# Operand rows of two quads side by side, bias additions on GpSimd, and a table of ranks in the planner

**Trace summary.** The page is one execution under the profiler, slowest core; times in us unless marked ns, Lnnn a source line. Parts: engine busy times, 40 slices in busy tenths (PEclk is TensorE's granted clock), DMA queues, the critical chain, the costliest instruction groups (busy, mean ns, idle before and its releaser), DMA issues. The chain is left out here.

```text
span 669.3 us, 16204 instructions; the slowest of 8 cores (656.1 to 669.3 us)
## 1 busy us (share of the span) xinstructions
PE 586.8 (88%) x6380; PEld 278.7 (42%) x6380; DVE 509.8 (76%) x1030; ACT 467.6 (70%) x639; POOL 137.5 (21%) x291
## 2 busy tenths in 40 slices
PE   6897868898988999999999998898989889899882
PEld 4453443333353644445534444533336443443321
DVE  6774978799967667597889699699888859899104
ACT  3946537585766697967687874778776858768990
POOL 2711500072400250000110063270000213000000
PEclk9998988698998899999999999999899979999996
DMA  4479299300378040048000105953039110000000
GB/s 100 89 149 143 69 178 149 150 3 1 78 132 138 1 128 22 2 68 131 2 2 1 52 1 152 194 108 100 2 45 132 33 50 2 1 2 9 2 2 8
DMA packets 16962, 44.05 MB, mean 66 GB/s; under 512 B 946, under 2 KB 6068, under 8 KB 16758
## 3 DMA queue, kind: packets, MB, share of 16 engines
q1 hardware_dynamic: 16856, 43.00, 32.9%
q0 software_dynamic: 32, 0.02, 0.0%
HBM read 27.67 MB, written 15.04 MB: 64 GB/s over the span
## 5 line engine op out<-in xcount | busy, mean ns | idle before, releaser
L1601 DVE TENSOR_REDUCE part_max<-work 128x1 f32<-128x512 f32 x576 | 358.6, 682 | 64.8 <-PE work L1307 63.7
L1437 ACT ACTIVATE probs<-work 128x1024 f32<-128x1024 f32 (+2 forms) x344 | 332.6, 1022 | 79.7 <-PE work L1225 73.8
L1244 PE MATMUL out_bank<-probs,vx 128*9 128x256 f32 (+2 forms) x2752 | 189.5, 389 | 7.0 <-issue 5.8
L1307 PE MATMUL work<-kx,qx 51*128 51x512 bf16 (+5 forms) x928 | 160.3, 330 | 7.5 <-DVE part_max L1601 4.0
L1225 PE MATMUL work<-qx,kx 51*128 51x256 bf16 (+3 forms) x1312 | 122.9, 280 | 21.2 <-ACT probs L1437 9.3
L1307 PEld LDWEIGHTS work<-kx,qx 51*128 51x128 bf16 (+1 forms) x928 | 47.0, 94 | 113.4 <-issue 69.5
L1244 PEld LDWEIGHTS out_bank<-probs,vx 128*9 128x9 f32 (+1 forms) x2752 | 58.9, 90 | 84.0 <-issue 44.3
L1225 PEld LDWEIGHTS work<-qx,kx 51*128 51x128 bf16 (+3 forms) x1312 | 52.7, 97 | 84.0 <-ACT probs L1437 27.7
L1813 POOL CAST max_part<-neg_max 128x8 bf16<-128x8 f32 x40 | 8.1, 203 | 277.2 <-DVE neg_max L1615 232.3
L1453 ACT CAST qx<-work 3x512 bf16<-3x512 f32 x80 | 45.8, 573 | 22.9 <-PE work L1346 21.6
L1826 POOL TENSOR_TENSOR rstd<-var_eps,half_neg 128x2 f32<-128x2 f32 x16 | 11.7, 729 | 137.6 <-DVE var_eps L1688 137.6
(11 more groups left out here) (142 smaller groups left out, 512.1 us busy)
## 6 DMA issues: line engine op xcount, KB each, us to landing
kx<-k_parts SPq DMA_DIRECT2D x12, 1200.8 KB
k_parts<-k_part SPq DMA_DIRECT2D x6, 1200.8 KB, 8.0
ctx_n<-in_ctxT_dram SPq DMA_DIRECT2D x6, 800.5 KB, 7.3
k_parts<-k_part SPq DMA_DIRECT2D x6, 800.5 KB, 8.2
k_parts<-k_part SPq DMA_DIRECT2D x6, 400.2 KB, 9.3
w_rest<-in_w_rest_dram SPq DMA_DIRECT2D x2, 930.0 KB, 24.5
phi<-in_mask_dram SPq DMA_DIRECT2D x2, 800.5 KB, 6.7
ctx_n<-in_ctx_dram SPq DMA_DIRECT2D x2, 768.0 KB
```

The source lines that it names most:

```text
L1244: last = nc.tensor.matmul(out_bank[HEAD_SUMS * h4:HEAD_SUMS * h4 + VW, seen], vx[k, j.b][0:m, tl, 4 * quad + h4, :], probs[0:m, slot, a, p ...
L1307: return nc.tensor.matmul(o_, qx[j.b][half, pair, 128 * i:128 * i + 128], kx[k, j.b][half, pair, at:at + n], start=start, stop=stop, tile_ ...
L1437: nc.scalar.activation(prob, score, ACT.Exp).then_inc(probs_ready.sem, 1)
L1601: nc.vector.tensor_reduce(part_max[:, slot - 2, h4, i, c:c + 1], s[:], AX_X, ALU.max).then_inc(free, 1)
```

**Timings so far.**

- Time, median of 3 runs: 670.32 us (668.36 to 676.19)
- The profiled execution: 671.34 us
- Its span, slowest core (the others): 669.3 us (656.1 to 664.5)
- TensorE matmul busy: 586.8 us, 88%
- VectorE busy: 509.8 us, 76%
- ScalarE busy: 467.6 us, 70%
- GpSimd busy: 137.5 us, 21%
- Mean granted TensorE clock, this core: 0.951

**Reference program.**

```python
def mha(q_in, kv_in):                      # 16 heads, 8 features each, exact float32 softmax
    Q = (q_in @ wq + bq); K = (kv_in @ wk + bk); V = (kv_in @ wv + bv)
    probs = softmax(einsum('bhqd,bhkd->bhqk', Q, K) / sqrt(8))
    return einsum('bhqk,bhkd->bhqd', probs, V) @ wo + bo
# block 0: x = ln(x + mha(x, x)); x = ln(x + mha(x, ctx)); x = ln(x + relu(x @ w1 + b1) @ w2 + b2)
# block 1: x += causal mha(ln(x)); x += mha(ln(x), ctx); x += relu(ln(x) @ W1 + b1) @ W2 + b2
# block 2: x = ln(x + masked mha(x, ctx) + bo)
# block 3: elu(x) and elu(ctx) in linear attention, then ln(x + attn)
```

**Change tried.** Three things. (1) The rows of two quads are made together: the projection weights' columns are turned into an order in which the features of quads 2z lie on partitions 0 to 63 and those of quads 2z+1 on 64 to 127, and each half goes through its own 64 rows of the array into its own bank. Weights and biases are put into that order on the chip: for p = 0 by ScalarE at the start, for the others by GpSimd. (2) The output biases of attentions 0, 1 and 4 and of both feed-forward layers are added to the residual by GpSimd beforehand, in new tasks "bop" and "bff"; VectorE's second addition goes. (3) The planner's constants are changed, and a table adds a rank of its own for some tasks, by attention and batch. Core of the diff:

```diff
-    if t[0] in ("mx", "mxt", "st"):
+    if t[0] in ("mx", "mxt", "st", "qr", "kr"):
         return [t + (0,), t + (1,)]
-    if t[0] in ("mt", "qr", "kr", "kproj", "vproj", "qproj", "tsu0", "tsu1", "tat", "op", "tX", "tT", "f0", "f1", "ff", "kv", "la"):
+    if t[0] in ("mt", "kproj", "vproj", "qproj", "tsu0", "tsu1", "tat", "op", "tX", "tT", "f0", "f1", "ff", "kv", "la"):
...
-    return ROW_TILES if t[0] in ("mx", "mxt", "st") else COLUMN_TILES if t[0] in ("mt", "pv") else WHOLE
+    return ROW_TILES if t[0] in ("mx", "mxt", "st", "qr", "kr") else COLUMN_TILES if t[0] in ("mt", "pv") else WHOLE
...
-        return [("pe", 0.655, 0.82), ("act", 0.59, 0.69)]
+        return [("pe", 0.655, 0.82), ("act", 1.18, 1.28)]
     if name == "kr":
-        return [("pe", 0.655, 0.82), ("dve", 0.66, 0.75)]
+        return [("pe", 0.655, 0.82), ("dve", 1.32, 1.41)]
...
-NEARLY = 0.32
-
-
-
-U_MX = 2
-
-U_ST = 4
-
-U_PV = 5
+NEARLY = 0.12
+
+
+
+U_MX = 1.0
+
+U_ST = 5.0
+
+U_PV = 5.5
...
-SELF_LEAD = 1
-
-CLOSING = 2.2
-
-LATER = 0
-
-LATER1 = 1
-
-KEYS_FIRST = -6
-
-BANK_APART = 0.1
+SELF_LEAD = 3.0
+
+CLOSING = 6.2
+
+LATER = 2.0
+
+LATER1 = 2.5
+
+KEYS_FIRST = -7.5
+
+BANK_APART = 0.25
...
-BATCH_LEAD = 0.5
-
-MX_BACK = 1
-
-HELD_RANK = -4
+BATCH_LEAD = 0.0
+
+MX_BACK = -2.5
+
+HELD_RANK = -9.0
...
+RANK_OF = {
+    ('f0', 1, 0): -7.5, ('f0', 1, 1): -4,
+    ('f1', 1, 0): -1, ('f1', 1, 1): -6.5, ('f1', 3, 0): 3.0, ('f1', 3, 1): 2,
+    ('ff', 1, 0): -1.5, ('ff', 1, 1): -8, ('ff', 3, 1): 1.0,
+    ('kproj', 1, 0): -2.5, ('kproj', 1, 1): 2.5, ('kproj', 4, 0): 0.5,
+    ('ksplit', 0, 0): 1.5, ('ksplit', 0, 1): -2, ('ksplit', 2, 1): -0.5,
+    ('lnA', 4, 0): 1,
+    ('mt', 2, 1): -4, ('mt', 3, 0): 6, ('mt', 3, 1): -3, ('mt', 4, 1): 5,
+    ('mx', 0, 1): -5.5, ('mx', 1, 0): 1, ('mx', 1, 1): -1, ('mx', 3, 0): 2, ('mx', 3, 1): 2.5, ('mx', 4, 0): 2.5, ('mx', 4, 1): -1.5,
...
+    own = RANK_OF.get((name, j.p, j.b), 0)
     if j == Job(0, 0):
-        return URGENCY.get(name, 0) - FIRST_LEAD
+        return URGENCY.get(name, 0) - FIRST_LEAD + own
     later = (LATER if j == Job(0, 1) else 0) + (LATER1 if j == Job(1, 1) else 0)
     if name == "kproj" and j == FIRST_CROSS:
-        return KEYS_FIRST
+        return KEYS_FIRST + own
     if name in ("kproj", "vproj") and (kind(j) == SELF or j.p == 1):
-        return (0 if kind(j) == SELF else 1) + later
+        return (0 if kind(j) == SELF else 1) + later + own
     lead = (BATCH_LEAD if j.b == 0 else 0) + (SELF_LEAD if kind(j) == SELF else 0)
-    return URGENCY.get(name, 0) - lead + later
+    return URGENCY.get(name, 0) - lead + later + own
...
-            for quad in range(NQUAD):
-                add("kr", j, quad, after=made + ([("begun", ("kr", j, quad - 1))] if quad else []))
+            for z in range(NQUAD // 2):
+                add("kr", j, z, after=made + ([("begun", ("kr", j, z - 1))] if z else []))
...
+        if j.p in BIASED_OP:
+            add("bop", j, after=[] if j.p == 0 else [("nlA" if j.p == 1 else "ff", before(j))])
+        if j.p in HAS_FF:
+            add("bff", j, after=[("nlA" if j.p == 1 else "lnA", j)])
         for name in finish_tasks(j.p):
-            last = add(name, j, after=[last] + ([("kv", j)] if name == "la" else []))
+            own = {"la": [("kv", j)], "op": [("bop", j)] if j.p in BIASED_OP else [], "ff": [("bff", j)]}
+            last = add(name, j, after=[last] + own.get(name, []))
...
+        fold_bf = sb("fold_bf", [128, HALF], BF16)
...
-        pick_q = sb("pick_q", [128, NPAIR, 3, 2, HALF], BF16)
-        pick_k = sb("pick_k", [128, NPAIR, 3, 2, HALF], BF16)
+        pick_q = sb("pick_q", [128, NPAIR // 2, 3, 2, HALF], BF16)
+        pick_k = sb("pick_k", [128, NPAIR // 2, 3, 2, HALF], BF16)
+        turn = sb("turn", [128, 128])
+        turned = {("q", p): sb(f"wq_turned{p}", [128, D]) for p in range(len(KIND))}
+        turned.update({("k", p): sb(f"wk_turned{p}", [128, D]) for p in range(len(KIND)) if KIND[p] == SELF})
...
+        def by_half(w):
+
+            return w.rearrange("k (d z u f) -> k u (d z) f", z=2, u=2, f=4)
+
+        def in_half_order(w):
+
+            return w[:].rearrange("k (u e f) -> k u e f", u=2, f=4)
...
                 elif name in ("qr", "kr"):
-                    quad = task[2]
+                    z = task[2]
                     if name == "qr":
                         pe.wait_ge(q_split.sem, q_split.at((j, "part2")))
                         pick, src = pick_q, q_part
                     else:
                         pe.wait_ge(k_split[k].sem, k_split[k].at((j, "part2", 0)))
                         pick, src = pick_k, k_part[k]
+                    for f in fills:
+                        ring.wait_free(pe, f)
                     for x in range(2):
                         for c in range(3):
-                            last = nc.tensor.matmul(banks[0][:, SQ * x:SQ * x + SQ], pick[:, 2 * quad + x, c, :, :], src[:, c, :],
-                                                    start=c == 0, stop=c == 2)
-                    last.then_inc(full[0], 1)
+                            for u in range(2):
+                                half = slice(HALF * u, HALF * u + HALF)
+                                last = nc.tensor.matmul(banks[u][:, SQ * x:SQ * x + SQ], pick[half, 2 * z + x, c, :, :], src[half, c, :],
+                                                        start=c == 0, stop=c == 2, tile_position=(HALF * u, 0))
+                                if x == 1 and c == 2:
+                                    last.then_inc(full[u], 1)
...
+            for c, w in (("q", wq[0]), ("k", wk[0])):
+                nc.scalar.copy(in_half_order(turned[c, 0]), by_half(w)).then_inc(weights_turned.sem, 1)
+            act.wait_ge(bias_turned, 1)
+            for tile, n, scale in ((bias_q[0], 0, SCALE), (bias_k[0], 1, 1.0), (bias_q[1], 2, SCALE)):
+                nc.scalar.activation(tile, out_bank[:, n:n + 1], ACT.Copy, scale=scale).then_inc(setup_act, 1)
...
                 elif name == "qr":
-                    quad = task[2]
-                    ring.wait_ready(act, fill)
-                    if quad == 0 and j.p:
+                    z = task[2]
+                    if z == 0 and j.p:
                         wait_last_use(act, before(j))
-                    elif quad == 0 and j.b == 0:
+                    elif z == 0 and j.b == 0:
                         act.wait_ge(setup_dve, N_SETUP_DVE)
-                    nc.scalar.activation(qx[j.b][:, 2 * quad:2 * quad + 2, :].rearrange("p h n -> p (h n)"), bank[:], ACT.Identity,
-                                         bias=ones_q[:, 0:1]).then_inc(q_rows.sem, 1)
+                    for u, f in enumerate(fills):
+                        ring.wait_ready(act, f)
+                        quad = 2 * z + u
+                        nc.scalar.activation(qx[j.b][:, 2 * quad:2 * quad + 2, :].rearrange("p h n -> p (h n)"), work[ring.bank(f)], ACT.Identity,
+                                             bias=ones_q[:, 0:1]).then_inc(q_rows.sem, 1)
...
-                    if name == "op":
-                        other, dst = x_nat[b], x_nat[b] if j.p == 2 else xa[b]
-                        bias, lab = bo.get(j.p), ("res", "bo")
+                    if name == "ff" or j.p in BIASED_OP:
+                        other = x_nat[b] if j.p == 0 else xa[b]
+                        dve.wait_ge(bias_added.sem, bias_added.at(("b" + name, j)))
                     else:
-                        other, dst = (ya[b], xa[b]) if j.p == 1 else (xa[b], x_nat[b])
-                        bias, lab = fb2[j.p], ("ff", "b2")
+                        other = x_nat[b]
+                    dst = x_nat[b] if (name, j.p) in (("op", 2), ("ff", 3)) else xa[b]
                     nc.vector.tensor_tensor(flat(dst), bank[:, 0:QT * D], flat(other), ALU.add).then_inc(post_v.sem, 1)
-                    if bias is not None:
-                        V(dve, j, lab[0])
-                        nc.vector.tensor_tensor(dst[:], dst[:], both(bias), ALU.add).then_inc(post_v.sem, 1)
...
+                elif name == "turn":
+
+                    pool.wait_ge(loaded[2 if j.p == 1 else 3], 16 * N_LOADS[2 if j.p == 1 else 3])
+                    which = [("q", 1)] if j.p == 1 else [("q", 2), ("k", 2), ("q", 3), ("q", 4)]
+                    for c, p in which:
+                        ins = nc.gpsimd.tensor_copy(in_half_order(turned[c, p]), by_half((wq if c == "q" else wk)[p]))
+                        if (c, p) == which[-1]:
+                            ins.then_inc(later_turned.sem, 1)
+                elif name in ("bop", "bff"):
+
+                    if j.p == 0:
+                        pool.wait_ge(loaded[2], 16 * N_LOADS[2])
+                        src, dst = x_nat[b], x_nat[b]
+                    elif j.p == 3:
+                        V(pool, j, "lnA.c1")
+                        src, dst = xa[b], xa[b]
+                    elif name == "bop":
```

(113 more changed lines are left out.)

47 lines of the change are left out of this document (31 added, 16 removed), and 3 rows, old and new, of the table RANK_OF.

**Forecast.** The prediction took TensorE to bound the kernel through most of the span. Its terms, 12 (rows) + 1.5 (bias) + 4 (ranks) - 1 (turned weights) = 16.5 us saved, gave 654 us, range 642 to 666.

**After the run.** Change in run time: -3.2%.

The changed kernel took 649.15 us (median of 4 runs, 647.42 to 653.01), the kernel before 669.83 us (668.36 to 676.19) in the same comparison: ratio 0.9682, 95% interval 0.9605 to 0.9758, so about 21 us or 3.2% faster. The medians of times are over all executions, while the ratios leave out those in which the cores of one die showed a lower granted clock and took longer.

The account below looks back on a forecast made before the run.

Parts of the forecast that it names:

- half of TensorE's time on the rows goes (19.5 us): Operand-row matmuls on TensorE: same number, two 64-row halves side by side, so 19.5 of 39 us goes.
- 60% of it is on the path (12 us): Of the 19.5 us of TensorE time saved on operand rows, 60%, 12 us, was counted as shortening the kernel.
- the bias additions bring 1.5 us: Ten bias additions, 4.3 us, move from VectorE to GpSimd ahead of time; 1.5 us counted as gain.
- the new ranks act on TensorE's gaps and bring 4 us: New task order acts on TensorE's gaps, some 6 to 9 us in each 100; given 4 us of gain.
- the turned weights cost 1 us at the start: Putting the projection weights into the new order was estimated to cost about 1 us at the kernel's start.
- The way to the other side: Strongest counter-case: order set for other durations, both work banks held at once; ranks and banks lose 20 us, giving 674 us.

**Why the prediction was right in direction and size, and which of its terms were wrong.**

**The main cause of the 21 us is that the operand rows of two quads go through the two halves of TensorE's rows at the same time.** With everything kept, the order of tasks on every engine included, and only both halves put on the same 64 rows of the array (which leaves out the features of the upper half), the kernel took 669.4 us in place of 649.2: ratio to the kernel before 0.9933 in place of 0.9682. TensorE's busy time on the operand rows was 45.0 us before, 25.3 us after, and 47.6 us in that run. The size of the gain also needs the new order of tasks: with the planner's old constants and no table the paired rows and the early bias took 662.97 us, ratio 0.9841 (0.9761 to 0.992), half of the gain, while the new order on the kernel before brought nothing, ratio 0.9985.

**That half of TensorE's time on the rows goes (19.5 us): right in mechanism and amount.** The groups show 45.0 - 25.3 = 19.7 us, and 24 such matmuls take 1.52 us in the chain in place of 2.78. The forecast took half of 39 us, from the pace in one stretch; the busy time was 45.0 us and fell by 44%, so the close agreement of 19.5 with 19.7 is in part luck. The Trainium skill, page "TensorE: Matmul & The Clock Gate", Part 3, "Packing small matmuls — row/col tiling", says that small matmuls with tile positions of their own run concurrently in the same array. The trace agrees, with 2.79 us for a stretch of 48 on two row groups against 5.18 us on one.

**That 60% of it is on the path (12 us): too low, for the order that the change has.** This is the share of TensorE's saving that shortens the span. Putting both halves on one row group added 22.3 us to the rows' busy time and 17 us (by the ratios) to 20 us (by the medians) to the kernel, so about three quarters of the saving by the ratios, up to nine tenths by the medians, are on the path. The doubt was that VectorE (84 to 88 us busy in 100 late in the span) and the hand-overs between engines would keep part of the saving. They kept little: TensorE's idle time is 82.5 us before, 80.7 us after and 665.5 - 588.9 = 76.6 us with both halves on one row group, so the span follows what TensorE has to do. In the planner's old order the share was about what was forecast, some 10.7 us (5 to 16 by the interval of the ratio), but not for the reason given: there TensorE's idle time was 662.5 - 578.6 = 83.9 us, much as before, and its busy time fell by only 8.2 us, because the matmuls of maxima and scores took 294.6 us in place of 283.2.

**That the bias additions bring 1.5 us: not borne out.** With the second additions back on VectorE (5.3 us of them, one of 0.44 us in the closing chain) the kernel took 647.8 us against 649.2. The two ratios, 0.9612 and 0.9682, lie within each other's intervals, so the worth of this part is none that the runs can tell. VectorE is busy 78% of the changed kernel's span.

**That the new ranks act on TensorE's gaps and bring 4 us: wrong in mechanism and size, and not a term of its own.** On the kernel before, constants and table together gave a ratio of 0.9985 (0.9949 to 1.0022), nothing. On the paired rows they took the ratio from 0.9841 to 0.9682, 1.6% or 10.7 us of 670. So about 10.7 us came with the old order and 10.7 more with the new one, and without concurrent halves the new order keeps 0.7%. The gaps hardly changed: TensorE's idle time on the paired rows is 83.9 us with the old ranks and 80.7 with the new ones, while its busy time falls from 578.6 to 564.9 us. With the old ranks the maxima occupy 165.7 us and the scores 128.9, with the new ones 159.0 and 121.3, at equal numbers of matmuls, 14.3 us less in all. The mean clock is not the cause: on a core of each run with a granted clock of 0.947 the two groups took 293.6 and 279.0 us. Why the order makes these matmuls take less of TensorE's time stays open.

**That the turned weights cost 1 us at the start: not seen.** The first matmul of the operand rows began at 8.3 us, and at 9.5 us before the change, although two copies of ScalarE now stand ahead of it. That beginning also depends on the order; what the copies cost shows better in ScalarE's first eviction of projected queries, which began at 5.80 us where it began at 5.71, so some 0.1 us.

**The way to the other side, an order that loses 20 us on the chip: it didn't come true for the change, but it was real.** The new constants without the table took 693.8 us, ratio 1.0315 (1.024 to 1.039), with ScalarE waiting 41.0 us for placed maxima where the changed kernel waits 14.4. On the paired rows the new constants alone are worse than the old ones (ratio 0.9841), and the table more than makes up for it; the trace of the kernel before doesn't show that.

The total came out at 649 for 654. In the old order the rows, the bias and the start together brought 10.7 us, where the forecast's terms for them come to 12 + 1.5 - 1 = 12.5, and the new order brought 10.7 on top, where it has 4. Taken the other way round, the order first, it brings nothing and the rest all. So the terms don't add up one by one as the sum has them, and that the total lies within 5 us is in part luck: a share that held only for the old order, a bias and a start that brought or cost next to nothing, and a term for the ranks that was too small by 6.7 us and had the wrong reason.

**What to carry to other kernels.**

Where TensorE is busy over 90% in the steady stretches, most of a saving on it can come through, here 17 to 20 us of 22 in the new order; but see whether its other work stays as long, since in the old order, with the idle time unchanged, longer maxima and scores took back half. A second engine that is 85% busy didn't by itself eat the saving here. When a contraction has 128 rows of which each output needs at most 64, sort the operands' rows so that two outputs use separate halves of the array and separate banks. After such a change, set the order anew: here the new order was worth 1.6% with the paired rows and nothing without them, and its constants without its table cost 3%, so its parts can't be judged apart.

**What the runs showed that was not expected.**

Matmuls on two row groups overlap even where they are issued in blocks. With six on rows 0 to 63 followed by six on rows 64 to 127, a stretch of 48 took 2.80 us, as with the halves interleaved (2.79), and the kernel took 646.1 us. Had the blocks overlapped only at their borders, the stretch would have taken about (48 - 7) x 0.108 = 4.4 us, an estimate from the 0.108 us that one row group takes for each. The Trainium skill, page "TensorE: Matmul & The Clock Gate", Part 3, "The mechanism", says that matmuls start and end strictly in program order; by that rule these 4.4 us would have been due. The measured 2.80 us differs, and the measurement decides. The starts in the trace show the order. The first three matmuls begin 0.108 us apart; the fourth begins 0.009 us after the third, and from there two rows of starts run side by side, each 0.109 us from one to the next. The matmuls that report a bank full, issued as the 6th and the 12th, begin as the 9th and the 14th. So the second block begins while half of the first is still to begin, and matmuls of different row groups don't begin in the order of the program.

A matmul on 64 rows is no quicker than one on 128. On one row group as on the whole array before the change, one of 256 columns began 0.109 us after the other, at a granted clock of 1.00; the chain's 2.78 us for 24 on the whole array and 2.59 us for 24 on one row group differ only because the latter are counted from the end of the matmuls ahead of them, 0.2 us after the first of the 24 had begun. What the change gained is side-by-side work, not shorter matmuls.
